# Two MLPs: the upward products done as seven block products per pair of blocks

### What does this kernel compute?

```python
# layer 0: x is (16, 256, 512), HID = 2048
h = _gelu_tanh((_ln(x) * (scale2 + 1.0) + shift2) @ Wfc1.T + bfc1)
x = x + (h @ Wfc2.T + bfc2) * gamma2
# layer 1: INTER = 2048
h = ada_rms(x, time_emb, ln2_w, ln2_tw)
mlp = jax.nn.silu(h @ Wg.T) * (h @ Wu.T) @ Wd.T
return res + mlp
```

### What does the change do?

The weights of fc1, gate and up are laid out by pairs of blocks. A pair is a 2 by 2 grid of quarters (even or odd block, first or second half of the contraction), and so are the features (first or second half of the contraction, first or second sequence). From pair 2 on in fc1 (six pairs), and from pair 1 on in gate and up (seven pairs), the product of the two grids is made from seven quarter products in Winograd's order, where eight stood before. The weight sums (four per piece) and the token sums (four per MLP) are made by GpSimd and split like everything else. TensorE adds products up in two banks; ScalarE keeps three states of them aside, and VectorE adds those back. Half steps of the downward product stand between the seven products. In the second MLP ScalarE writes the scaled features out in full (`keep_tokens`), which were not kept before. Products are 256 columns wide; gate and up stand side by side in a bank. The first blocks of each MLP are done as before.

```diff
-ANGLES_AT = 7
-LAG0, LAG1 = 5, 3
+ANGLES_AT = 3
+FAST0, FAST1 = 2, 1
+LAG0, LAG1 = 6, 2
+SUMS = 4
+QUARTER = 2 * P
...
+    def make_sums(self, pool, n):
+
+        e = SUMMED.index(n)
+        raw, out = self.raw[n % RING], self.sum_raw[SUM_SLOT[e]]
+        a11, a12, a22, a21 = [raw[:, i * QUARTER:(i + 1) * QUARTER] for i in range(4)]
+        s1, s2, s3, s4 = [out[:, i * QUARTER:(i + 1) * QUARTER] for i in range(4)]
+        pool.wait_ge(*self.arrival(n))
+        pool.wait_ge(*self.sum_freed[e])
+        pool.tensor_tensor(s3, a11, a21, ALU.subtract).then_inc(self.sum_step, 1)
+        pool.tensor_tensor(s1, a21, a22, ALU.add).then_inc(self.sum_step, 1)
+        pool.wait_ge(self.sum_step, 4 * e + 1)
+        pool.tensor_tensor(s2, a22, s3, ALU.subtract).then_inc(self.sum_step, 1)
+        pool.wait_ge(self.sum_step, 4 * e + 3)
+        pool.tensor_tensor(s4, a12, s2, ALU.subtract).then_inc(self.sum_step, 1)
+
...
         dve.wait_ge(self.high_ready, self.splits.index(n) + 1)
+        if n in SUMMED:
+            dve.wait_ge(self.sum_step, 4 * SUMMED.index(n) + 4)
...
+                def token_sums(m, stage):
+
+                    pool.wait_ge(h32_ready[0], h32_count(stage, 1))
+                    pool.wait_ge(h32_ready[1], h32_count(stage, 1))
+                    b11, b21, b12, b22 = [h32_of(stage, b)[:, pair, :, :].rearrange("p i l -> p (i l)") for b in range(NB) for pair in range(2)]
+                    t1, t3, t2, t4 = [t_raw[:, i, :] for i in range(4)]
+                    pool.tensor_tensor(t1, b12, b11, ALU.subtract).then_inc(m.t_sum, 1)
+                    pool.tensor_tensor(t3, b22, b12, ALU.subtract).then_inc(m.t_sum, 1)
+                    pool.wait_ge(m.t_sum, 1)
+                    pool.tensor_tensor(t2, b22, t1, ALU.subtract).then_inc(m.t_sum, 1)
+                    pool.wait_ge(m.t_sum, 3)
+                    pool.tensor_tensor(t4, b21, t2, ALU.subtract).then_inc(m.t_sum, 1)
...
+                stream.make_sums(pool, fast0[0])
+                token_sums(m0, MLP0)
+                stream.make_sums(pool, fast0[1])
+                stream.make_sums(pool, fast0[2])
                 bias_residual(1, 0, b2)
+                stream.make_sums(pool, fast0[3])
                 bias_residual(1, 1, b2)
+                for n in fast0[4:]:
+                    stream.make_sums(pool, n)
                 for t in range(TT):
                     reciprocal_root(ATTENTION1, t)
...
-                for t in range(TT):
+                for t in range(TB):
                     reciprocal_root(MLP1, t)
+                stream.make_sums(pool, fast1[0])
+                for t in range(TB, TT):
+                    reciprocal_root(MLP1, t)
+                token_sums(m1, MLP1)
+                for n in fast1[1:]:
+                    stream.make_sums(pool, n)
 
...
+                def keep_tokens(b):
+
+                    for pair in range(2):
+                        act.wait_ge(hl_ready, 4 * MLP1 + 2 * b + pair + 1)
+                        for i in range(2):
+                            c = 2 * pair + i
+                            ins = act.activation(h32_of(MLP1, b)[:, pair, i, :], bank("h", MLP1, b, pair)[:, i * L:(i + 1) * L], ACT.Copy,
+                                                 scale=mod1[:, 1, c, b:b + 1])
+                        ins.then_inc(h32_ready[pair], 1)
...
+                stream.split_high(act, fast0[0])
+                stream.split_sums_high(act, fast0[0])
...
-                load_table(ACT.Silu)
-                for j in range(NJ):
-                    silu_gate(j)
-                    high_u(m1, j)
-                    for n in SPLIT1[j]:
-                        stream.split_high(act, n)
+                    if b:
+                        load_table(ACT.Silu)
+                    keep_tokens(b)
+                stream.split_sums_high(act, gate_pieces[FAST1])
+                silu_gate(0)
+                high_u(m1, 0)
+                for i in range(3):
+                    token_high(m1, i, i + 1)
+                silu_gate(1)
+                high_u(m1, 1)
+                token_high(m1, 3, 4)
+                stream.split_sums_high(act, up_pieces[FAST1])
+                stream.split_high(act, down_pieces[0])
+                for q in range(FAST1, NJ // 2):
+                    keep_first(1, m1, q, FAST1, C)
+                    if q + 1 < NJ // 2:
+                        stream.split_high(act, gate_pieces[q + 1])
+                        stream.split_sums_high(act, gate_pieces[q + 1])
+                    keep_middle(1, m1, q, FAST1, C)
+                    keep_seventh(1, m1, q, FAST1, C)
+                    if q + 1 < NJ // 2:
+                        stream.split_high(act, up_pieces[q + 1])
+                        stream.split_sums_high(act, up_pieces[q + 1])
+                    stream.split_high(act, down_pieces[q])
+                    silu_pair(q)
+                    high_pair(m1, q)
 
...
+                def quarter_products(out, weight, tokens_of, first, last):
+
+                    for kk in range(2):
+                        done = split_products(pe, out, [w[:, kk * P:(kk + 1) * P] for w in weight], [t[kk] for t in tokens_of],
+                                              first and kk == 0, last and kk == 1, True)
+                    return done
+
...
+                def fast_step(n, m, q, first, stage, keys, down_key, downs, between):
+
+
+                    i = q - first
+                    width = len(keys)
+                    ps = next_bank(pe, "P", n, q)
+                    pe.wait_ge(hl_ready, 4 * (stage + 1))
+                    for x, key in enumerate(keys):
+                        stream.wait_for(pe, key, q * PIECE)
+                        done = quarter_products(ps[:, columns(x)], stream.quarter(key, q, 0), feature_pair(0, 0), x == 0, x == width - 1)
+                    done.then_inc(m.products, 1)
+                    rs = next_bank(pe, "R", n, q)
+                    for x, key in enumerate(keys):
+                        done = quarter_products(rs[:, columns(x)], stream.quarter(key, q, 1), feature_pair(1, 0), x == 0, x == width - 1)
+                    done.then_inc(m.products, 1)
+                    for j, part in downs[:between[0]]:
+                        half_down(m, down_key, j, part)
+                    pe.wait_ge(m.snapped, 3 * i + 1)
+                    pe.wait_ge(m.t_low, 3)
+                    for x, key in enumerate(keys):
+                        stream.wait_for_sums(pe, key, q)
+                        done = quarter_products(ps[:, columns(x)], stream.sums(key, q, 2), token_sum(T2), False, x == width - 1)
+                    done.then_inc(m.products, 1)
+                    pe.wait_ge(m.summed, 3 * i + 1)
+                    for x, key in enumerate(keys):
+                        done = quarter_products(rs[:, columns(x)], stream.sums(key, q, 3), token_sum(T3), x == 0, x == width - 1)
+                    done.then_inc(m.products, 1)
+                    for j, part in downs[between[0]:between[1]]:
+                        half_down(m, down_key, j, part)
+                    pe.wait_ge(m.snapped, 3 * i + 2)
+                    pe.wait_ge(m.t_low, 4)
+                    for x, key in enumerate(keys):
+                        done = quarter_products(ps[:, columns(x)], stream.sums(key, q, 1), token_sum(T1), False, x == width - 1)
+                    done.then_inc(m.products, 1)
+                    pe.wait_ge(m.snapped, 3 * i + 3)
+                    for x, key in enumerate(keys):
+                        done = quarter_products(rs[:, columns(x)], stream.quarter(key, q, 2), token_sum(T4), False, x == width - 1)
+                    done.then_inc(m.products, 1)
+                    for j, part in downs[between[1]:between[2]]:
+                        half_down(m, down_key, j, part)
+                    pe.wait_ge(m.summed, 3 * i + 2)
+                    for x, key in enumerate(keys):
+                        done = quarter_products(ps[:, columns(x)], stream.sums(key, q, 4), feature_pair(1, 1), False, x == width - 1)
+                    done.then_inc(m.products, 1)
+                    for j, part in downs[between[2]:]:
+                        half_down(m, down_key, j, part)
...
+                def block_odd_first(n, m, q, first, width, out):
+                    dve.wait_ge(m.snapped, 3 * (q - first) + 1)
+                    dve.wait_ge(m.products, 7 * (q - first) + 2)
+                    dve.wait_ge(m.act_ready, 2 * q)
+                    dve.tensor_tensor(out, bank("R", n, q)[:, 0:width], first_product[:, 0:width], ALU.add).then_inc(m.summed, 1)
+
+                def block_even_second(n, m, q, first, width, out):
+                    dve.wait_ge(m.snapped, 3 * (q - first) + 3)
+                    dve.wait_ge(m.products, 7 * (q - first) + 5)
+                    dve.tensor_tensor(out, bank("P", n, q)[:, 0:width], seventh[:, 0:width], ALU.add).then_inc(m.summed, 1)
+
...
```

(65 more changed lines are left out.)

237 lines of the change are left out of this document (191 added, 46 removed).

### What does the profiler show before the change?

How to read it: one execution, slowest core, us unless ns; L and a number is a source line. 1 busy time by engine, 2 the same in 40 slices (tenths; PEclk the granted TensorE clock), 3 DMA queues, 4 the chain that set the end, 5 groups by cost and what they waited for, 6 DMA issues and landing times.

```text
span 449.9 us, 6491 instructions; the slowest of 8 cores (442.9 to 449.9 us)
## 1 busy us (share of the span) xinstructions
PE 415.5 (92%) x2380; PEld 329.1 (73%) x2380; DVE 257.7 (57%) x589; ACT 197.2 (44%) x423; POOL 97.5 (22%) x93
## 2 busy tenths in 40 slices
PE   5599997986979799999998989999999999999997
PEld 4398775665668688888887766568988888888885
DVE  0468789997786584533346887746454244253222
ACT  2155276786542494644301479721542242242220
POOL 0101235698350700000001465620000000000000
PEclk9779999998999999999999998999999999999999
DMA  4998782400001732232305021012231341330002
GB/s 125 319 220 107 203 266 110 142 1 1 2 0 36 247 93 95 94 95 70 139 1 163 27 83 59 0 48 93 63 123 47 99 138 47 97 94 1 0 0 93
DMA packets 12559, 40.97 MB, mean 91 GB/s; under 512 B 2288, under 2 KB 2544, under 8 KB 11504
## 3 DMA queue, kind: packets, MB, share of 16 engines
q1 hardware_dynamic: 12528, 40.56, 30.4%
HBM read 39.50 MB, written 1.05 MB: 90 GB/s over the span
## 4 chain that ended last, share of the span: by engine, by line
PE 73%; DVE 9%; POOL 5%; issue 5%; ACT 4%; DMA 3%; SPq 1%; POOLq 0%; DVEq 0%; ACTq 0%
PE psF L151 13%; PE psF L153 13%; PE psF L152 13%; PE psS L151 8%; PE psS L152 8%; PE psS L153 8%; DMA ring_section<-WadaT 3%; POOL prob_sb L448 2%; PE psF L789 2%; POOL x_sb L460 1%; PE psF L742 1%; PE psF L354 1%; PE psF L905 1%; PE psS L780 1%; PE psF L724 1%
## 5 line engine op out<-in xcount | busy, mean ns | idle before, releaser
L131 DVE TENSOR_TENSOR ring_low<-ring_raw,ring_high 128x1024 fp32r<-128x1024 f32 (+1 forms) x53 | 67.2, 1280 | 9.9 <-ACT ring_high L126 9.9
L448 POOL TENSOR_TENSOR prob_sb<-prob_sb,rd_sb 128x512 f32<-128x512 f32 x48 | 54.6, 1160 | 43.1 <-DVE rd_sb L1201 43.1
L152 PE MATMUL psF<-hl_sb,ring_high 128*128 128x512 f32 x160 | 63.3, 395 | 0.0
L153 PE MATMUL psF<-hh_sb,ring_low 128*128 128x512 f32 x160 | 63.2, 395 | 0.0
L151 PE MATMUL psF<-hh_sb,ring_high 128*128 128x512 f32 x160 | 63.1, 394 | 0.0
L126 ACT ACTIVATE ring_high<-ring_raw 128x1024 fp32r<-128x1024 f32 (+1 forms) x53 | 54.3, 1040 | 7.1 <-DMA ring_raw<-qkvT 7.1
L151 PE MATMUL psF<-ring_high,hh_sb 128*128 128x512 f32 (+1 forms) x112 | 44.3, 396 | 2.4 <-issue 1.0
L151 PE MATMUL psS<-ring_high,uh 128*128 128x512 f32 x112 | 44.3, 396 | 0.0
L152 PE MATMUL psS<-ring_low,uh 128*128 128x512 f32 x112 | 44.3, 396 | 0.0
L153 PE MATMUL psS<-ring_high,ul 128*128 128x512 f32 x112 | 44.3, 396 | 0.0
L437 POOL TENSOR_TENSOR rstd_sb<-var_sb,minus_half_sb 128x1 f32<-128x1 f32 x16 | 10.8, 676 | 154.1 <-DVE var_sb L1061 106.1
(11 more groups left out here) (144 smaller groups left out, 760.0 us busy)
## 6 DMA issues: line engine op xcount, KB each, us to landing
ring_section<-WadaT SPq DMA_DIRECT2D x6, 1024.0 KB, 9.1
ring_raw<-fc1T SPq DMA_DIRECT2D x8, 512.0 KB, 5.8
ring_raw<-fc2T SPq DMA_DIRECT2D x8, 512.0 KB, 5.7
ring_raw<-gateT SPq DMA_DIRECT2D x8, 512.0 KB, 4.0
ring_raw<-upT SPq DMA_DIRECT2D x8, 512.0 KB, 3.5
ring_raw<-downT SPq DMA_DIRECT2D x8, 512.0 KB, 3.5
ring_raw<-qkvT SPq DMA_DIRECT2D x6, 512.0 KB, 13.0
x_sb<-x SPq DMA_DIRECT2D x4, 256.0 KB, 10.9
```

Of the source, the lines that this page charges most:

```text
L131: dve.tensor_tensor(self.low[n % RING][:, 0:width], self.raw[n % RING][:, 0:width], self.high[n % RING][:, 0:width].bitcast(F32), ALU.subt ...
L152: pe.matmul(out, stat[0], mov[1], start=False, stop=False)
L153: return pe.matmul(out, stat[1], mov[0], start=False, stop=last)
L448: pool.tensor_tensor(p, p, rd[:, h % SLOTS, :].unsqueeze(2).to_broadcast([P, TB, L]), ALU.mult).then_inc(a.even_ready, 1)
```

### How long did it take before?

| what | before |
|---|---|
| time, median of 2 runs | 464.87 us |
| profiled execution, its own time | 451.71 us |
| profiled execution, span of the slowest core (core 3) | 449.9 us |
| TensorE busy | 415.5 us (92%) |
| VectorE busy | 257.7 us (57%) |
| ScalarE busy | 197.2 us (44%) |
| GpSimd busy | 97.5 us (22%) |
| TensorE's share of the chain that ended last | 73% |
| VectorE, low part of a weight piece, mean of one | 1280 ns |
| ScalarE, high part of a weight piece, mean of one | 1040 ns |
| VectorE, gated product / low part of an activation, mean of one | 692 / 693 ns |
| second MLP, 352 to 370 us: TensorE, VectorE, ScalarE, GpSimd busy | 18.00, 6.85, 6.16, 0.00 us |
| granted TensorE clock in that stretch | 1.00 |
| granted TensorE clock, mean of core 3 | 0.981 |

### What was predicted before the run?

The prediction took the kernel to be bound by TensorE where the change acts. Its terms, -13.1 us saved, +12 us in the second MLP and +3 us in the first, gave about +2 us: 467.0 us, range 460 to 473.

### What happened to the run time?

Change in run time: +5.6%.

The changed kernel takes 479.05 us (median of 11 runs, 477.48 to 498.0), the kernel before on the same chip 465.04 us (median of 10 runs, 452.52 to 467.78): 14.0 us or 3.0% slower. In most runs of either kernel a pair of cores or more has a lower granted TensorE clock than the rest, and the run is 11 to 13 us longer, so like is compared with like by these medians, or by the profiled executions, which have no such cores: 466.5 us against 451.71 us, 14.8 us or 3.3%. The ratio given for the two, 1.0561 (95% interval 1.0483 to 1.0639), is that of some 478 us to some 453 us and overstates the change. The forecast was 467.0 us, about 2 us slower, with a range of 460 to 473.

A forecast was written before the change was run, and what follows sets the result against it.

The forecast's parts named there:

- The saving (13.1 us): Both MLPs: seven block products for eight save TensorE 3.9 us in fc1, 9.2 us in gate and up, 13.1 us together.
- The start of the second MLP: Start of the second MLP's fast steps: GpSimd's sums after the Silu table, then VectorE's queue, delay TensorE; charged 12 us.
- in the first MLP ... 3 us: First MLP: ScalarE waits for GpSimd's sums ahead of its modulation, and the angles stand in the shorter queue; charged 3 us.
- In the steady pairs VectorE costs nothing: Steady pairs: VectorE has some 10 us of work against TensorE's 15.5 us, so it adds no time.
- its way to 476 us: New waits: granted clock falls, next 20 us run at half speed, giving 476 us; slower by over 2% given 0.10.

### Why was the prediction wrong?

**The main cause.** The kernel is 14 to 15 us slower (479.05 against 465.04 us; 466.5 against 451.7 us in the profiled executions) because at the start of the fast steps of each MLP the sums on GpSimd, and VectorE's queue behind them, keep TensorE waiting for longer than all the fast steps save. The stages lost 28.1 us, 11.4 in the first MLP and 16.7 in the second, and the fast steps save 13.1 us. In the second MLP TensorE lost 13.8 us between 331.3 and 347.2 us. With GpSimd's sums cut to 2 columns and nothing else changed in any queue, the two MLPs took 8.0 and 9.5 us less and the profiled execution 450.4 us. The cost has two parts, the length of GpSimd's eight sums in the chain together with an order that put everything behind them, and the slowing of VectorE and GpSimd by each other while both read SBUF. In the second MLP the cut sums brought the held product 9.0 us forward, 6.5 us of it by the first part and 2.5 us by VectorE's own shorter instructions; for the first MLP no run parts the two.

**The saving (13.1 us) was right.** A pair of gate and up takes 15.49 us with its downward products, and took 16.8 us in the kernel before; a pair of fc1 without a wait takes 10.54 us, and took 11.2 us.

**The start of the second MLP was the right mechanism, but sized too small.** The prediction charged 12 us, for token sums on GpSimd behind ScalarE's table load, the sums of the up piece behind them, and VectorE's queue behind those. A stage 7.5 us longer where 9.2 us are saved means a loss of 16.7 us. The places were as forecast: VectorE waited 9.40 us for the up piece's sums, and TensorE 4.66 us for that piece and 7.02 us for ScalarE's copy at the end of the line. The length of the chain was nearly right too: TensorE went on 22.6 us after the table load (324.58 to 347.17 us), where the forecast had 20.4 to 22.4 us (317.6 to 338 or 340 us). In it GpSimd's eight sums took 8.0 us, a little less than forecast (a token sum 1.30 us, against 1.3 to 1.5), and VectorE's work beside GpSimd was longer: low parts taken at 0.7 us ran at 1.2 us, one of 1024 columns at 1.76 us in place of 1.3. The 4.7 us that were missing are 1.8 us at the wait itself (13.8 us against 12), 2.2 us at the 1.2 GHz level behind it, which stood in no term, and 0.7 us elsewhere in the stage. With the up piece's sums ahead of the token sums, and the splits ahead of the gated product, this stage took 7.2 us less.

**The step that failed is "in the first MLP ... 3 us", for ScalarE's wait for GpSimd ahead of its modulation and for the angles in the shorter queue.** The stage is 7.5 us longer where 3.9 us were saved, so 11.4 us were lost. By the rows of the slowest core, where the stage was 98.1 us and lost 12.1: TensorE starts the second sequence's half products 2.5 us later after the transposes, waits 4.7 us in five places later (0.23, 2.10, 0.20, 0.97, 1.24 us), and loses some 3.6 us more at the 1.2 GHz level (156.5 to 160.7 us and 171.0 to 174.4 us, granted clock 0.50 and 0.51). With the modulation put first the wait ahead of the half products, 4.3 to 5.8 us from core to core, fell to between 1.3 and 2.6 us and the stage by 2.2 us, so that this was the smaller part. What the term left out is that every low part of the whole start stands beside GpSimd's sums: without their columns the stage was 8.0 us shorter, 89.4 us, below the 89.9 us of before. That a shorter pair (10.5 us, against 15.5 us in the second MLP) leaves less room for such a delay is argued, not shown.

**"In the steady pairs VectorE costs nothing"** held in the second MLP, where TensorE never waits over 0.3 us after 352 us although VectorE and GpSimd slow each other there too. It did not hold in the first (waits of 0.97 and 1.24 us as late as 184 and 206 us). The 0.97 us went when GpSimd's sums were cut to 2 columns. The 1.24 us stayed: they belong to the angle work on ScalarE, whose two table loads of 1.28 us and two sines stand from 202.38 to 205.70 us ahead of the copy that TensorE needs. The kernel before has the same two table loads and no such wait.

**The clock.** The prediction kept it for its way to 476 us. It did fall to 0.50 behind the waits, but products ran at it for 3.4 to 4.8 us at a time and not for 20 us: with the waits filled by idle products the stages won 2.2 and 1.8 us, and the product held longest in the second MLP started no earlier. These 4.0 us stood in no term of the sum. What the Trainium skill says in "TensorE: Matmul & The Clock Gate", section "What's actually happening", is that activity releases a throttled default state; by that rule a wait is paid a second time behind it, and the trace agrees, with 18 products in 4.21 us after the 4.66 us of idle time.

**The mutual slowing.** In a kernel with both orders mended, GpSimd's token sum took 1.30 us alone and 2.28 us when a low part of VectorE was under way, two low parts of 1024 columns 1.55 and 2.32 us where 1.22 us was usual, and VectorE's gated product 0.68 us as ever. The ends of these five alternate between the engines (318.62, 319.70, 320.86, 321.94, 323.10 us), about one instruction's own time apart. The Trainium skill, "SBUF — State Buffer", section "Who interferes with whom", states that a VectorE instruction with two inputs in SBUF contends with a GpSimd instruction that reads SBUF, and that one with at most one such input, outside VectorE's 2-port modes, does not; the trace agrees, the low parts having both inputs in SBUF and the gated product one in PSUM. The section also calls the shared pair of ports an exclusive lock; the alternating ends agree with that, and both engines' instructions get longer because each in turn waits for the other's. So the price is not a fixed factor but what is left of the other engine's instruction, and short instructions suffer most: an angle instruction of VectorE with one input in SBUF (`turns<-turns`, 0.23 us in the kernel before) took 1.22 us beside a GpSimd instruction of 1.30 us; whether it ran in one of the 2-port modes no run shows. The kernel before had the slowing already, at the start of its first MLP (timeline of VectorE, core 3; the same kind of instruction with GpSimd idle, and beside a GpSimd instruction that ran from 150.42 to 151.71 us):

```profile
139.91 0.69 DVE L1095 TENSOR_TENSOR hl_sb<-h_sb,hh_sb 128x512 fp32r<-128x512 f32 x1 [0.70 <-ACT hh_sb L532]
...
150.63 1.63 DVE L1095 TENSOR_TENSOR hl_sb<-h_sb,hh_sb 128x512 fp32r<-128x512 f32 x1 [0.29 <-ACT hh_sb L532]
```

**The rest of the first MLP.** With both orders mended and the token sums on VectorE the first MLP is still 3.8 us longer than before, so 7.7 us are lost there. Of these TensorE waits 4.44 us, on every core, for a block sum behind the angles of the next attention, which took VectorE 6.8 us beside GpSimd and 2.0 us in the kernel before, and 1.15 to 1.24 us for the sines on ScalarE. What stays open is whether the angles at another place in the queue would bring these back, as no run moves them.

### What carries over to other kernels?

An algorithm that trades products for sums is paid for where it starts: follow the first operand that TensorE needs through every queue, and look for an instruction that everything else stands behind. Where VectorE and GpSimd both read their inputs from SBUF, price an instruction as its own time plus what is left of the other engine's, up to one whole instruction: here that made 2.32 us of 1.22 us, and 1.22 us of 0.23 us. A mean over a group hides this; look at its shortest and longest. Sums whose inputs are there early belong ahead of those whose inputs come late.

### What did the runs show that was not expected?

- GpSimd's sum of two tiles takes 0.20 us at 2 columns, 0.72 us at 256 and 1.30 us at 512 with VectorE idle; the 0.55 us of its one-column power had suggested a high fixed cost. The 0.812 us that the kernel before has for 64 columns is the mean of four between 0.32 and 1.30 us.
- VectorE's low part of 512 columns takes 0.68 us alone and 1.2 to 1.8 us beside GpSimd; the mean over the eight of a run was 1.15 us in the changed kernel and 0.68 us where GpSimd kept still until they were done.
- The seven products of 256 columns ran at the same rate per column as 512-column ones, with 42 weight loads where there were 24.
